# Second bias behind the rows' store, eighth expert behind the first gather, first batch's rows stored earlier

**Trace summary.** How to read it: one execution, slowest core, us unless ns; L and a number is a source line. 1 busy time by engine, 2 the same in 40 slices (tenths; PEclk the granted TensorE clock), 3 DMA queues, 4 the chain that set the end, 5 groups by cost and what they waited for, 6 DMA issues and landing times.

```text
span 50.8 us, 1445 instructions
## 1 busy us (share of the span) xinstructions
PE 43.4 (85%) x445; PEld 40.4 (80%) x445; DVE 33.5 (66%) x177; ACT 23.1 (45%) x83; POOL 32.9 (65%) x76
## 2 busy tenths in 40 slices
PE   1999999996799999979799999999999999994000
PEld 1998789984798998959687998999999999972000
DVE  1007946999389799699985979787584886472000
ACT  0075655797699899400033256146146146400000
POOL 3781598927405982765777777777777777677610
PEclk9999999999999999999999999999999999999965
DMA  0398359999999999600676222767766671111110
GB/s 0 81 364 196 33 147 403 330 304 347 387 343 290 306 343 383 221 34 13 198 133 193 56 56 56 263 145 256 232 211 244 174 266 53 52 48 48 40 49 13
DMA packets 9848, 9.29 MB, mean 183 GB/s; under 512 B 1972, under 2 KB 7103, under 8 KB 9837
## 3 DMA queue, kind: packets, MB, share of 16 engines
q1 hardware_dynamic: 8312, 7.09, 45.4%
q0 software_dynamic: 640, 1.23, 9.4%
q10 hardware_dynamic: 885, 0.84, 4.9%
HBM read 6.29 MB, written 1.22 MB: 148 GB/s over the span
## 4 chain that ended last, share of the span: by engine, by line
DMA 26%; PE 24%; DVE 16%; issue 12%; POOL 9%; ACT 2%; POOLq 2%; DVEq 2%; ACTq 0%
DMA token_rows<-rows 12%; PE bank L1105 9%; DMA gat<-token_rows,src_row 8%; PE bank L1131 7%; DMA x_sb<-in_x 7%; POOL out L419 6%; DVE s_sb L631 3%; PE bank L1022 2%; DVE hT L847 2%; POOL rstd L340 2%; POOLq L62 2%; DVE nsmax L636 2%; DVE xs L837 2%; PE bank L1015 2%; DVE stats L606 2%
## 5 line engine op out<-in xcount | busy, mean ns | idle before, releaser
L419 POOL DMA_INDIRECT out<-y_sb,dst_row x10 | 9.9, 989 | 3.6 <-issue 2.6
L933 PE MATMUL bank<-ones_bf 128*128 128x128 bf16 x130 | 10.6, 239 | 1.1 <-DVE ones_bf L598 1.1
L414 POOL DMA_INDIRECT gat<-token_rows,src_row x9 | 9.0, 1004 | 3.4 <-issue 2.1
L933 PEld LDWEIGHTS bank<-ones_bf 128*128 128x128 bf16 x130 | 9.5, 109 | 1.3 <-DVE ones_bf L598 1.1
L540 ACT COPY xsT<-bank 128x128 f32<-128x128 f32 x10 | 2.7, 266 | 13.8 <-PE bank L1093 12.7
L1131 PE MATMUL bank<-w_sb,hT 128*128 128x128 f32 x56 | 7.9, 281 | 0.0
L1105 PE MATMUL bank<-xsT,w_sb 128*128 128x128 f32 x56 | 7.5, 277 | 0.1
L1131 PEld LDWEIGHTS bank<-w_sb,hT 128*128 128x128 f32 x56 | 6.9, 191 | 0.3
L1105 PEld LDWEIGHTS bank<-xsT,w_sb 128*128 128x128 f32 x56 | 6.8, 193 | 0.2 <-ACT xsT L540 0.2
L340 POOL TENSOR_TENSOR rstd<-varp,half 128x4 f32<-128x4 f32 x4 | 4.1, 1029 | 4.3 <-DVE varp L681 2.6
L847 DVE TENSOR_SCALAR hT<-bank,b1T 128x128 f32<-128x128 f32 x14 | 4.3, 345 | 2.5 <-PE bank L1105 2.5
(11 more groups left out here) (174 smaller groups left out, 86.0 us busy)
## 6 DMA issues: line engine op xcount, KB each, us to landing
w_sb<-in_L_ffn_w SPq DMA_DIRECT2D x9, 256.0 KB, 6.0
w_more<-w_sb SPq DMA_DIRECT2D x6, 256.0 KB, 2.9
w_sb<-in_L_ffn_w SPq DMA_DIRECT2D x1, 1024.0 KB, 8.2
w_sb<-in_L_ffn_w SPq DMA_DIRECT2D x1, 768.0 KB, 4.9
token_rows<-rows ACTq DMA_DIRECT2D x2, 276.0 KB, 5.6
x_sb<-in_x SPq DMA_DIRECT2D x2, 256.0 KB, 3.4
b_wide<-in_L_ffn_b SPq DMA_DIRECT2D x1, 512.0 KB, 8.4
b_more<-b_wide SPq DMA_DIRECT2D x3, 64.0 KB
```

The lines of the kernel that those rows point to most:

```text
L414: pool.indirect_dma_start(gat[:, j, :], None, rows_dram, bass.IndirectOffsetOnAxis(src_row[:, j:j + 1], 0)).then_inc(gathered[j], 16)
L419: pool.indirect_dma_start(out_dram, bass.IndirectOffsetOnAxis(dst_row[:, j:j + 1], 0), y_sb[:, j, :], None, bounds_check=N - 1, oob_is_err ...
L933: pe.matmul(to[:, 0:P], ones_bf[:, :], ones_bf[:, :], start=True, stop=True)
```

**Starting point.**

| what | value |
|---|---|
| median of three runs | 52.9 us |
| the profiled execution | 52.62 us, its span 50.8 us |
| TensorE busy | 43.4 us (85%) |
| VectorE, GpSimd, ScalarE busy | 33.5, 32.9, 23.1 us |
| row stores issued (ScalarE's queue) | 16.45 and 16.93 us, landed after 4.9 to 6.2 us |
| slot numbers of the first gathers written (VectorE) | 22.39 to 22.56 us |
| DMA share from 19 to 21 us, and from 21 to 23.2 us | 1.01, 0.11 |
| last scatter issued (GpSimd) | 47.43 us |

**Computes.**

```python
x = x + xattn(layernorm(x), ctx, Wq, bq, Wk, bk, Wv, bv)      # x: (2, 512, 128)
xf = layernorm(x).reshape(-1, 128)
wf = top-2 of softmax(xf @ gate_w + gate_b), 0 elsewhere       # (1024, 8)
out = zeros_like(xf)
for i in range(8):
    wi = wf[:, i:i + 1]
    y = relu(xf * wi @ w1[i] + b1[i]) @ w2[i] + b2[i]          # hidden width 512
    out = where(wi > 0, y, out)
x = x + out
```

**Patch.** The load of the second bias moves from ahead of the wait for the row stores to behind it. The load of expert 0 moves from there to behind the wait for the first gather, which stands behind the wait for the table. On ScalarE, the first batch's store is issued after its second copy of rows, and the fourth spread of slot numbers moves behind both stores.

```diff
                 for e in range(lo_e, hi_e):
                     sp.dma_start(w2_sb[:, e], w2[e].rearrange("(c p) d -> p c d", p=P)).then_inc(experts_loaded, 16)
+
+            sp.wait_ge(rows_stored, 16 * B)
             sp.dma_start(b2_wide[:, :, :], b2.rearrange("e d -> (e d)").rearrange("(a f) -> a f", a=1)
                          .to_broadcast([P, E * D])).then_inc(b2_loaded, 16)
-
-            sp.wait_ge(rows_stored, 16 * B)
-            sp.dma_start(w1_sb[:, 0], w1[0]).then_inc(expert0_loaded, 16)
-            sp.dma_start(w2_sb[:, 0], w2[0].rearrange("(c p) d -> p c d", p=P)).then_inc(expert0_loaded, 16)
             sp.wait_ge(table_ready, 1)
             tiles = sp.value_load(table[0:1, T:T + 1], min_val=T, max_val=J)
...
             sp.wait_ge(experts_loaded, 16 * (2 + S))
-            sp.wait_ge(expert0_loaded, 32)
             sp.wait_ge(b2_loaded, 16)
             sp.wait_ge(b1T_ready, 1)
+
             sp.wait_ge(gathered[1], 16)
+            sp.dma_start(w1_sb[:, 0], w1[0]).then_inc(expert0_loaded, 16)
+            sp.dma_start(w2_sb[:, 0], w2[0].rearrange("(c p) d -> p c d", p=P)).then_inc(expert0_loaded, 16)
+            sp.wait_ge(expert0_loaded, 32)
             copy_expert(0)
...
+            def store_rows(b):
+                act.wait_ge(x1_ready, 2 * (b + 1))
+
+                act.wait_ge(var_ready, B + b + 1)
+                act.dma_start(rows_store[b], rows[:, b].rearrange("p i c -> p (i c)")).then_inc(rows_stored, 16)
+
             for k in range(2 * B):
                 act.wait_ge(stats_ready, k + 1)
                 act.copy(rows[:, k // 2, k % 2 * 2:k % 2 * 2 + 2, 0:EXT],
                          bank[4 + k][:, 0:2 * EXT].rearrange("p (i d) -> p i d", i=2)).then_inc(x1_ready, 1)
                 if k < 2:
                     spread_slots(k + 1)
-
-            for b in range(B):
-                if b == B - 1:
-                    spread_slots(3)
-                act.wait_ge(x1_ready, 2 * (b + 1))
-
-                act.wait_ge(var_ready, B + b + 1)
-                act.dma_start(rows_store[b], rows[:, b].rearrange("p i c -> p (i c)")).then_inc(rows_stored, 16)
+                if k == 1:
+                    store_rows(0)
+            store_rows(1)
+            spread_slots(3)
```

**Forecast.** Row stores narrowly bound the kernel up to the first gather, then TensorE runs almost gapless and scatters end it. Loss 2.6 less gain 0.6 is 2.0, or 1.0 with a 3.5 us landing; middle 1.5 gives 54.4 us, range 53.0 to 55.4.

**Effect.** New time over old: 1.017, so slower.

The change makes the kernel slower: 53.39 us median of six runs (53.12 to 53.45) against 52.66 us for the kernel before (six runs), a ratio of 1.017 with a 95% interval of 1.0107 to 1.0232, so whether it is slower by over 2% stays open. A ratio uses, of each kernel, the runs within 1.5% of its fastest; a median is of all its runs. The profiled execution took 53.44 us with a span of 51.6 us, where the kernel before had 52.62 and 50.8.

A forecast was written before the change was run, and what follows sets the result against it.

The forecast's parts named there:

- the slack of the last tile: TensorE's last tile: third copy, issued at 37.80, lands at 40.7 and is wanted at 43.03, leaving 2.3 us.
- the loss: Synchronous queue: expert 0's load between table and copies delays them beyond the slack; 2.6 us lost, less with a quicker landing.
- the delay of the first copy: Synchronous queue: first copy comes 6.55 us behind the table, 4.9 us later than before, after the load and a register load.
- The place was right: Last tile on TensorE: the three copies follow each other in the queue, so the third comes too late for TensorE.
- the gain: First gather: row stores land before the slot numbers, so it starts about 0.7 us sooner; about 0.6 us reaches the experts.
- the likeliest outcome named: Whole kernel: slower by over 2%, chance 0.68; within 2% 0.24, faster by over 2% 0.08.
- The way to a faster kernel that was named: Expert 0's load lands in under 2.5 us, the slack hides it, only the earlier gather counts: 52.3 us.

**Why the prediction was right, and which of its steps failed.**

**The cause.** The prediction said that the synchronous queue reaches the first gather only after the table, that expert 0's load would then stand between the table and the copies of the late experts (those of the three further tiles), and that their delay would use up the slack of the last tile. That is what happened, and within the spread of the runs it is the whole of the loss. With the change as it is, the kernel took 53.39 us, 1.7% above the kernel before. With the wait of the copies for expert 0's landing taken away (and the table kept from naming expert 0), and every load left in its place, it took 52.52 us, level with the kernel before (ratio 1.0003, 0.9954 to 1.0052). With expert 0's load behind the first gather but ahead of the table it took 52.58 us, level too. With expert 0's load alone moved, in the kernel before, it took 53.34 us, the same as the whole change within the spread of the runs.

**The size of the loss.** It was put at 1.6 to 2.6 us and measured 0.87 us, as the difference of 53.39 and 52.52 us. One term that was too large is the delay of the first copy: 4.9 us was predicted, from a load whose second half takes 1.12 us to issue and lands 4.5 us after it begins. That landing was read where the load ran beside the first gather. Where the change puts it, the second half issued in 0.44 us and landed after 3.3 us, so the first copy came 5.4 us behind the table instead of 1.7, a delay of 3.7 us; the third copy was delayed by 3.45 us. The slack was also put too small: 2.3 us, counted to TensorE's first use of the third copy with a landing of 2.9 us, and the third copy landed in about 2.4 us, 41.25 to 43.67. The place was right: in the profiled execution the third copy holds up TensorE's weight load by 0.4 us, the last biases add 0.1 us, and the second layer's weights under 0.1 us. That is 0.6 us; for the other 0.3 us of the loss these rows show no place.

**The size and the place of the gain.** The first gather was to start 0.7 us sooner, and 0.6 us of that was to reach the experts. That step failed. The stores did land about 1.4 us sooner, at 21.8 instead of 23.2 us, and that came from the second bias: with the earlier store alone they landed no sooner. But the gather stood at 23.95 us, 0.8 us behind the end of its slot numbers (23.16); in the kernel before it had come 0.9 us behind them. In the four executions whose slot numbers came last, the gather stood 0.8 us behind them each time. So of the 0.9 us of idle time that the profile of the kernel before put down to the stores, only a tenth of a microsecond was to be had: a second condition was met almost as late. The amount differs between executions: with expert 0's load alone moved, where the stores are as before, the gather stood 1.3 us behind its slot numbers, so 0.5 us was to be had there.

**What was gained instead.** The first gather landed 3.3 us after its issue instead of 3.8; expert 0's 512 KB no longer ran beside it. With nothing beside it, it took 2.8 us. With expert 0 right in front of it, it took 3.8 us in the kernel before and 4.9 in the kernel that had only the stores moved, a difference that stays open. With expert 0 and the second bias both in front of it, VectorE had it after 5.3 us, and that kernel took 54.0 us and more. The Trainium skill, in "DMA: Bandwidth & Descriptors", section "Issuing engines are not separate DMA queues", says that transfers from the scalar, sync and gpsimd queues run on the same 16 DMA engines and interleave; these landings agree, as load and gather came from different queues.

**What was left out.** On ScalarE the last spread of slot numbers, which ran beside the issue of the second store (16.83 and 16.93 us), now comes behind it (17.71 and 17.34). So the parts of x come later to TensorE, and the ranks (each token's place among those of its expert) with them: VectorE waited 0.48 us for the rank matmuls instead of 0.29, and the path from the choice of the experts to the ranks grew from 1.04 to 1.23 us. That is 0.2 us against the change at this place. What this and the quicker gather are each worth at the end was not measured; without the copies' wait the kernel is level with the kernel before, so together they come to nothing that the runs resolve.

The forecast time of 54.4 us was 1.0 us too long: 0.2 us because it was counted from 52.9 us, where six runs of the kernel before have a median of 52.66, and 0.8 us because the loss was oversized by more than the gain was. The two errors have opposite signs, so that the time fell near the forecast at all is in part luck; and the likeliest outcome named, slower by over 2%, is not shown, as the interval reaches from 1.1 to 2.3%. The way to a faster kernel that was named was an expert 0 that lands in under 2.5 us, so that the slack hides it. It landed in 3.3 us. That limit was miscounted too: a landing of 4.5 us was to lose 2.6 us, so by the same sum it takes one of 1.9 us to lose nothing.

**What to carry to other kernels.**

The synchronous queue issued its transfers in program order, and one wait for a load held back all copies behind it, by 3.7 us here: before moving a load behind an event, look at which other waits stand ahead of it there, and how much slack the last transfer behind it has. When the profile says that an engine waited for one event, check when the other conditions of the same instruction were met and how long it takes from them to the start; only the difference is gain. And price a moved load by the traffic at its new place, and its old neighbours by what they take without it.

**What the runs showed of the hardware.**

- A load of 512 KB on the synchronous queue goes with a later landing of a gather through GpSimd: 2.8 us with nothing beside it, 3.0 to 3.3 us with a load of 512 KB issued 1.6 to 2.1 us ahead, and with one issued 0.3 us ahead 3.8 us in one run and 4.9 in another, a difference whose cause stays open.
- The first gather started about 0.8 us after the slot numbers that released it, in each of the four runs in which they came last (idle time of 0.82 and 0.83 us in the rows), but 0.3 us after the row stores where these came last. GpSimd's own work before it ended within 0.03 us of the slot numbers each time, so the rows do not tell which of the two the 0.8 us counts from.
- The same load took 1.12 us to issue in the kernel before and 0.43 to 0.45 us in all other runs.
- TensorE's eight matmuls from about 4.3 us on took 0.61 us in all in the kernel before and 1.06 us after the change, ahead of anything that was changed, while the granted clock of 4 to 7 us stands at 1.00 in both. Both values occur among the experiments, and the fastest profiled execution (52.33 us, without the copies' wait) had the long one. After the change the matmuls behind them are slower too, and the choice of experts comes at 20.29 us, where it came at 19.80 in that fastest execution. The cause stays open, and so does whether the other runs of the change had it.
